# Key loads of a rotary projection in four portions, first queries loaded in its last group

### Which function is being tuned?

```python
qkv = hidden_states @ Wqkv.T + bqkv
qkv = qkv.reshape(b, s, 3, NH, HD).transpose(2, 0, 3, 1, 4)
q, k, v = (qkv[0], qkv[1], qkv[2])
...
q = jnp.concatenate([q_rot, q_pass], axis=-1)
k = jnp.concatenate([k_rot, k_pass], axis=-1)
logits = jnp.einsum('bhqd,bhkd->bhqk', q, k) * scale
probs = jax.nn.softmax(logits + causal_mask, axis=-1)
L = jnp.eye(s, dtype=probs.dtype) - jnp.tril(probs, -1)
rhs = jnp.diagonal(probs, axis1=-2, axis2=-1)[..., None] * v
A = jax.scipy.linalg.solve_triangular(L, rhs, lower=True)
```

### What was edited?

The key loads are issued in four portions of six, one at the start of each of the groups 3 to 6. ScalarE also issues the 12 query transfers of block 0 at the start of group 7. The buffers of the queries become three tensors, of which the first exists from the projection on; the query semaphores are made outside both stages; SyncE's first query loads are those of the blocks 1 and 2 alone.

```diff
+def load_queries(eng, q_blk, src, p, loaded):
+
+    half, i = p // TPB, p % TPB
+    for n in range(NSLOT):
+        for b2 in range(2):
+            eng.dma_start(q_blk[n * HD:(n + 1) * HD, b2 * NH:(b2 + 1) * NH, :],
+                          src[SLOTS_Q[n], 0, half * 2 + b2][:, :, i * P:(i + 1) * P]).then_inc(loaded, 16)
...
                 def step(g, b, pair, first, last):
                     act.wait_ge(parts_stored[b], 16 * (pair + 1))
-                    if g == GROUPS // 2 + 1:
-                        for c in range(4):
-                            load_keys(act, k_all, k_source(parts), 0, c, k_loaded[c])
+                    if GROUPS // 2 - 1 <= g < GROUPS - 1:
+                        c = g - GROUPS // 2 + 1
+                        load_keys(act, k_all, k_source(parts), 0, c, k_loaded[c])
+                    if last:
+                        load_queries(act, q_first, k_source(parts), 0, q_loaded[0])
...
-        q_blk = sb("q_blk", [KROWS + 3, 3, HEADS2, P], BF16)
...
+        q_blk = [q_first] + [sb(f"q_blk{b}", [KROWS + 3, HEADS2, P], BF16) for b in (1, 2)]
...
-                for p in range(3):
-                    load_q(p)
+                for p in range(1, 3):
+                    load_queries(sp, q_blk[p % 3], src, p, q_loaded[p])
                 shift_rows(0)
                 shift_rows(1)
                 for p in range(2 * NB):
                     if p + 3 < 2 * NB:
                         sp.wait_ge(m["scored"], LAST["any", p])
-                        load_q(p + 3)
+                        load_queries(sp, q_blk[p % 3], src, p + 3, q_loaded[p % 3])
```

More of the change, by code:

```diff
@@ L691, in load_keys, with rotary_projection @@
                       src[SLOTS_K[n], 1, half * 2 + c // 2][:, c % 2 * 8:c % 2 * 8 + 8]).then_inc(loaded, 16)
-def rotary_projection(nc, x_sb, x_rest, const, w_qkv, b_qkv, parts, v_sb, qk_own, k_all, k_loaded, ones_in):
+def load_queries(eng, q_blk, src, p, loaded):
[4 more added lines that the diff above has]
+                          src[SLOTS_Q[n], 0, half * 2 + b2][:, :, i * P:(i + 1) * P]).then_inc(loaded, 16)
+def rotary_projection(nc, x_sb, x_rest, const, w_qkv, b_qkv, parts, v_sb, qk_own, k_all, k_loaded, ones_in, q_first,
+                      q_loaded):
     with nc.cleanup_on_exit(), ExitStack() as ctx:
@@ L1019, in solve_plan, with softmax_and_solve @@
     return out
-def softmax_and_solve(nc, x_sb, const, parts, a_sb, qk_own, k_all, k_loaded, ones_in):
+def softmax_and_solve(nc, x_sb, const, parts, a_sb, qk_own, k_all, k_loaded, ones_in, q_first, q_loaded):
     NB = TPB
@@ L1058, in softmax_and_solve @@
         m = {n: sem(n) for n in names}
-        q_loaded = [sem(f"q_loaded{b}") for b in range(3)]
         eye = const["eye"]
@@ L1121, in _ @@
                 src = k_source(parts)
[L1123 to L1129, removed]
                 def shift_rows(p):
@@ L1133, in shift_rows @@
                     for s in range(3):
-                        sp.dma_start(q_blk[KROWS + s:KROWS + s + 1, p % 3],
+                        sp.dma_start(q_blk[p % 3][KROWS + s:KROWS + s + 1],
                                      shift_parts[:, s]).then_inc(m["shift_in"], 16)
-                for p in range(3):
-                    load_q(p)
+                for p in range(1, 3):
+                    load_queries(sp, q_blk[p % 3], src, p, q_loaded[p])
                 shift_rows(0)
@@ L1379, in measure @@
                             own = c + w == W
-                            mm = pe.matmul(out[:, c:c + w], q_blk[0:KROWS, p % 3, h, :],
+                            mm = pe.matmul(out[:, c:c + w], q_blk[p % 3][0:KROWS, h, :],
                                            k_all[0:KROWS, h, c:c + w], start=True, stop=not own)
@@ L1396, in own @@
                         out = room(t)[:, h * P:(h + 1) * P]
-                        mm = pe.matmul(out, k_all[:, 8 * t.a + h, i * P:(i + 1) * P], q_blk[:, p % 3, 8 * t.a + h, :],
+                        mm = pe.matmul(out, k_all[:, 8 * t.a + h, i * P:(i + 1) * P], q_blk[p % 3][:, 8 * t.a + h, :],
                                        start=True, stop=True)
@@ L1408, in scores @@
                             mm = pe.matmul(room(t)[:, at:at + P], k_all[:, h0 + x, (j0 + y) * P:(j0 + y + 1) * P],
-                                           q_blk[:, t.p % 3, h0 + x, :], start=True, stop=True)
+                                           q_blk[t.p % 3][:, h0 + x, :], start=True, stop=True)
                     mm.then_inc(m["scored"], 1)
@@ L1890, in build @@
             ones_in = mid.enter_context(nc.semaphore("ones_in"))
-            with nc.sbuf_tensor("k_all", [KROWS + 3, HEADS2, SEQ], BF16) as k_all:
+            q_loaded = [mid.enter_context(nc.semaphore(f"q_loaded{b}")) for b in range(3)]
+            with (nc.sbuf_tensor("k_all", [KROWS + 3, HEADS2, SEQ], BF16) as k_all,
+                  nc.sbuf_tensor("q_first", [KROWS + 3, HEADS2, P], BF16) as q_first):
                 rotary_projection(nc, x_sb, x_rest, const, io["L1_attn_Wqkv"], io["L1_attn_bqkv"], parts, a_sb, qk_own,
-                                  k_all, k_loaded, ones_in)
-                softmax_and_solve(nc, x_sb, const, parts, a_sb, qk_own, k_all, k_loaded, ones_in)
+                                  k_all, k_loaded, ones_in, q_first, q_loaded)
+                softmax_and_solve(nc, x_sb, const, parts, a_sb, qk_own, k_all, k_loaded, ones_in, q_first, q_loaded)
             weights = [mid.enter_context(nc.sbuf_tensor(f"moe_w{n}", shape, F32)) for n, shape in enumerate(
```

### Where does the old version spend its time?

How to read it: one execution, slowest core, us unless ns; L and a number is a source line. 1 busy time by engine, 2 the same in 40 slices (tenths; PEclk the granted TensorE clock), 3 DMA queues, 4 the chain that set the end, 5 groups by cost and what they waited for, 6 DMA issues and landing times. The chain is left out here.

```text
span 2637.2 us, 51130 instructions
## 1 busy us (share of the span) xinstructions
PE 2113.7 (80%) x20792; PEld 1377.3 (52%) x20792; DVE 1414.5 (54%) x2978; ACT 1016.3 (39%) x1954; POOL 862.2 (33%) x1440
## 2 busy tenths in 40 slices
PE   6888879997763477878875377788887699999997
PEld 4666645554432344555454244554466466666664
DVE  5777643324854567656734566657735434334332
ACT  2222211111325456667844456667852121221120
POOL 2444411113541765532450666423452200000000
PEclk9999989998985566776685566765687799999999
DMA  3000000003295100000054110010004000000000
GB/s 123 2 1 2 1 0 1 0 0 109 80 159 61 14 15 13 14 14 14 7 72 47 14 14 14 14 14 2 2 3 147 0 9 9 8 0 8 8 8 16
DMA packets 92569, 68.59 MB, mean 26 GB/s; under 512 B 56547, under 2 KB 83683, under 8 KB 92227
## 3 DMA queue, kind: packets, MB, share of 16 engines
q1 hardware_dynamic: 88800, 59.08, 10.9%
q10 hardware_dynamic: 3555, 6.49, 1.7%
HBM read 43.99 MB, written 20.97 MB: 25 GB/s over the span
## 5 line engine op out<-in xcount | busy, mean ns | idle before, releaser
L1311 ACT ACTIVATE att_ps_s<-att_ps_s,att_neg_max 128x256 f32<-128x256 f32 (+7 forms) x512 | 365.8, 721 | 248.5 <-DVE att_neg_max L1182 248.0
L1380 PE MATMUL att_ps_s<-k_all,att_q_blk 96*128 96x512 bf16 (+3 forms) x768 | 299.5, 490 | 110.7 <-ACT att_ps_s L1311 89.4
L1182 DVE TENSOR_REDUCE att_neg_max<-att_ps_s 128x1 f32<-128x640 f32 (+7 forms) x352 | 346.1, 1026 | 58.0 <-PE att_ps_s L1383 55.7
L1168 POOL TENSOR_TENSOR att_outer<-att_leaf,att_inverse 128x31 f32<-128x31 f32 (+15 forms) x496 | 251.9, 508 | 278.4 <-DVE att_leaf L1219 240.8
L1172 POOL TENSOR_TENSOR att_inverse<-att_inverse,att_outer 128x31 f32<-128x31 f32 (+15 forms) x496 | 268.6, 542 | 38.9
L1828 PE MATMUL moe_ps_y<-moe_w,moe_hT 128*128 128x256 f32 x1152 | 262.1, 381 | 3.1 <-DVE moe_hT L1715 3.1
L1812 PE MATMUL moe_ps_h<-moe_xT,moe_w 128*128 128x512 f32 x576 | 261.7, 598 | 0.0
L1726 DVE SCALAR_TENSOR_TENSOR moe_acc<-moe_ps_y,moe_comb,moe_acc 128x256 f32<-128x256 f32 x256 | 106.2, 477 | 288.4 <-PE moe_ps_y L1828 288.4
L1828 PEld LDWEIGHTS moe_ps_y<-moe_w,moe_hT 128*128 128x128 f32 x1152 | 219.3, 191 | 64.7 <-issue 32.5
L1336 ACT ACTIVATE att_probs<-att_ps_s 128x1024 f32<-128x1024 f32 x168 | 170.7, 1026 | 146.0 <-PE att_ps_p L1421 87.7
L1770 ACT ACTIVATE moe_hT<-moe_ps_h 128x512 f32<-128x512 f32 x128 | 69.5, 594 | 354.1 <-PE moe_ps_h L1812 288.6
(11 more groups left out here) (214 smaller groups left out, 3546.4 us busy)
## 6 DMA issues: line engine op xcount, KB each, us to landing
qk_parts<-rot_stage SPq DMA_DIRECT2D x8, 1536.0 KB, 5.9
att_q_blk<-qk_parts SPq DMA_DIRECT2D x192, 64.0 KB, 4.0
k_all<-qk_parts ACTq DMA_DIRECT2D x24, 256.0 KB, 23.3
k_all<-qk_parts SPq DMA_DIRECT2D x24, 256.0 KB, 11.3
x_rest<-x_sb SPq DMA_DIRECT2D x1, 4096.0 KB, 18.5
x_sb<-x_rest SPq DMA_DIRECT2D x8, 512.0 KB, 4.4
moe_w<-in_L_ffn_w SPq DMA_DIRECT2D x16, 256.0 KB, 5.7
out_x<-x_sb SPq DMA_DIRECT2D x8, 512.0 KB, 2.9
```

Of the source, the lines that this page charges most:

```text
L1168: pool.tensor_tensor(t, leaf[:, k + 1:LEAF, k].unsqueeze(2).broadcast_to([P, below, w]), inverse[:, k, 0:w].unsqueeze(1).broadcast_to([P, ...
L1182: dve.tensor_reduce(neg_max[:, t.p % 2, t.a:t.a + n], room(t).rearrange("p (n w) -> p n w", n=n)[:, :, 0:W], AX, ALU.max, negate=True).the ...
L1311: last = act.activation(out, out, ACT.Exp, bias=neg_max[:, t.p % 2, h:h + 1], accum_out=total[:, t.p % 2, h:h + 1])
L1380: mm = pe.matmul(out[:, c:c + w], q_blk[0:KROWS, p % 3, h, :], k_all[0:KROWS, h, c:c + w], start=True, stop=not own)
```

### How fast was the old version?

| | |
|---|---|
| time, three runs | 2648.28 us median (2639.0, 2648.28, 2648.73) |
| the profiled execution | 2639.01 us, its span 2637.2 us |
| TensorE matmul busy | 2113.7 us, 80% of the span |
| VectorE busy | 1414.5 us, 54% |
| ScalarE busy | 1016.3 us, 39% |
| GpSimd busy | 862.2 us, 33% |
| granted TensorE clock, mean | 0.812 of full speed |
| third layer's projection | about 622 to 799 us of the span |
| first matmul of the attention stage | 808.82 us |

### Did it help?

Faster: a run takes 0.81% less time than it did.

The changed kernel takes 2623.84 us, median of 6 runs (2615.06 to 2631.4), against 2647.65 us for the kernel before (6 runs, 2639.0 to 2649.81). The ratio is 0.9919, with a 95% interval of 0.9898 to 0.994: 0.81% faster, or 21.4 us with an interval of 15.9 to 27.0 us when worked out from the ratio. The profiled execution took 2615.06 us, its span is 2613.3 us.

What follows compares the result with a forecast made beforehand. Two waits, not an engine's work, were taken as the bound: ScalarE's key burst and the first queries. 16.0 - 3 - 1.5 + 5.4 = 17 us from 2648.3 gives 2631, lowered to 2629 us for the clock; range 2617 to 2643.

Steps and rivals of the forecast that it cites:

- two waits: Third layer's projection: ScalarE issuing 24 key loads, 24.88 us; attention start: TensorE idle 20.27 us until the first queries land.
- the price of a portion: Projection, start of a group: six key issues take 6.2 us against 5.80 us of ScalarE idleness, costing 0.5 to 1 us.
- a steadier projection: Projection: it may keep TensorE's clock up, so the likeliest time was put at 2629 us, below the sum's 2631.
- The burst's price: Projection group with all 24 key loads: 34.5 us between copies instead of 18.6, about 16.0 us of every engine's time.
- The price of the four portions: Projection, four groups with six key loads each: about 3 us in all, so 13 us of the 16 are gained.
- the price of an issue: ScalarE's key loads in the projection: 24.88 / 24 = 1.04 us for each issue.
- The query issues: Last projection group: twelve issues at 0.55 us are 6.6 us, about ScalarE's idle stretch; counted as 1.5 us of cost.
- The start of the attention stage: First matmul there waits for clearing of the score rooms, 4.6 us, instead of queries, 10.0 us: 5.4 us gained.
- The next bound: Attention start, once queries are there: clearing of the score rooms, ending 4.6 us after the start.
- The queries of the second block: Attention stage: first in SyncE's queue, landing at about 10 us while the first block is worked on, so the gain stays.
- The way to a slower end: Projection: transfers beside stores hold ScalarE's queue twice as long an issue, 12.4 us a portion: 2660 us; slower, chance 0.05.

### Why was the prediction right?

**The main cause.** ScalarE issues the key loads from its own queue, between its other work. 24 loads in one go held it for 25 us in one group of the projection, and every other engine with it, as they need ScalarE's results. In portions of six the issues (3.2 to 3.6 us each) fit into an idle stretch of 6 us that ScalarE has at the start of each group anyway. With the four portions alone, and the queries loaded as before, the projection stage was 16.9 us shorter and the kernel 13.5 us faster (8.5 to 18.8). With the early queries alone it was 2.6 us faster, not clear of zero.

**The forecast as a whole.** Forecast were 2629 us, with 17 us of gain in the sum; measured were 2623.84 us, 21.4 us of gain by the ratio, while the two traces show 19.9 us as the change's. The mechanism was right: two waits, both shortened. The term that was most mis-sized is the price of a portion. Of the forecast, 2 us were a guess that a steadier projection keeps TensorE's clock up. The mean granted clock of the projection was 0.85 before and 0.87 after, but its 448 matmuls were busy for 120.9 and 122.2 us, so the traces show no time won by it.

**The burst's price, forecast 16.0 us.** The group with it lasted 34.53 us and the next one 18.55; an undisturbed group lasts 18.02 (700.06 to 718.08). Together they cost 34.53 + 18.55 - 2 x 18.02 = 17.0 us. The forecast took the 18.6 us of the following group as the undisturbed length and missed 1 us.

**The price of the four portions, forecast 3 us.** It was 0.2 us: four groups took 72.3 us (679.31 to 751.59) where four undisturbed ones take 72.1. The step that failed is the price of an issue, taken as the mean of the burst: ScalarE's idle time of 24.88 us divided by 24 issues. A burst's issues don't all cost the same: 15 went at about 0.6 us each and the later ones at 1.0 to 3.3 us. The long issues began once about 4 MB had been issued, which is what this text means by a full queue. With the same bytes in 12 transfers the burst still took 27 us, and with the burst cut into two portions twelve of the original transfers took 7.2 us. The mean of a full queue says nothing about a short portion.

**The query issues, forecast 1.5 us.** They cost 1.2 us, as the twelve issues of 8.42 us exceed the idle stretch a little. With the burst left in place they cost 3.5 us, because ScalarE had to wait for a store that the burst had slowed to 21.3 us.

**The start of the attention stage, forecast 5.4 us.** It was 5.3 us. The next bound was read rightly: VectorE's clearing of the score rooms (the buffers that the scores are written to), which ends 4.6 us after the start. The queries of the second block, forecast to be there in time, were: no wait of TensorE for them is in the trace, and the shifted scores of the first block begin 22.2 us after the first matmul in both kernels.

**Nothing was given back.** From the first to the last score matmul it took 1162.2 us before and 1162.0 us after, so the earlier start carries through to the end. Terms that the runs show: 17.0 - 0.2 - 1.2 + 5.3 = 20.9 us; one early group of the projection, before any key load was issued, lasted 19.0 us instead of 18.0 in the profiled execution (two of the other traces have such a group too) and takes 1 us of it away, which leaves the 19.9 us of the trace.

**The way to a slower end** was that transfers beside the stores would hold ScalarE's queue twice as long per issue. They did not: the median issue took 0.45 us, against 0.73 us in the burst. The forecast gave no price to what did slow down, the stores. Beside a portion of six loads a store took 16.1 to 16.4 us instead of 5.9 and landed 0.3 to 0.6 us before ScalarE waited for it. That this term stayed at nothing was a narrow escape that the forecast had not worked out: with the keys in two portions of twelve the stores took 26 to 27 us, ScalarE waited for them in the next group, and the two portions cost 2.4 us in all where the four of six cost 0.2 (one profiled execution; how much of it is the stores' and how much the longer issues' was not separated).

### What carries over to other kernels?

An engine that issues transfers between its own work pays for them only when the queue fills or when the issues outlast its idle stretch: look for a long idle time that "issue" ended, and cut the burst into portions that fit the idle stretch of each round. Check also what else uses the DMA engines at that time: here the stores beside the loads became nearly three times as slow, and a portion of twelve made ScalarE wait for them though its issues took only 7.2 us. Take the price of an issue from the first ones of a burst, not from its mean. The Trainium skill, page "DMA: Bandwidth & Descriptors", section "Rules for kernel authors", advises to issue a transfer early, compute, and wait for its semaphore late; the early queries agree with it (5.3 us of waiting gone for 1.2 us of issuing), and the burst shows the bound here: an early issue is only free for an engine that the queue doesn't hold.

### What did the runs show of the hardware?

- ScalarE's queue took about 4 MB of loads quickly (15 transfers of 256 KB, or 8 of 512 KB) and the rest slowly: an issue rose from 0.45 or 0.56 us (medians) to between 1.0 and 3.3 us, or to between 4.2 and 7.0 us for the larger ones. Fewer and larger transfers saved no time. That the queue then takes a transfer only as an earlier one lands is likely but not shown.
- A store of 1536 KB from SyncE's queue landed 5.9 us after its issue when it was alone, 16.1 to 16.4 us beside six loads of 256 KB from ScalarE's queue, 26.0 to 26.7 us beside twelve and 26.9 us beside the burst of 24.
- The time of one and the same kernel goes with the granted TensorE clock. Of 23 runs of the kernel before, the fastest (2636.53 us) had a mean granted clock of 0.814 and the slowest (2652.52 and 2652.32 us) had 0.804 and 0.802. These 16 us are as much as the larger part of the change is worth. In two profiled executions, those with the keys in portions and the queries late, the stretch from first to last score matmul took 1174.8 and 1177.3 us in place of 1162 to 1164 in the four others. In the first of these two the matmuls of that stretch were busy 18.8 us longer than before (861.4 against 842.6 us), at a granted clock of 0.63 against 0.65. Whether that is chance or goes with the timing of those two kernels was not settled.
